# Last image's first four blocks summed on TensorE behind the routing product, and the third image's two late blocks added by VectorE

## Chip, cores and metric

The kernel runs on the 8 cores of one Trainium2 chip. Every core works on its own four images and none talks to another. The metric is the device time in microseconds of the slowest core.

## What is computed

The input is 32 images of 128 channels and 32x32 pixels. Cut to what matters here:

```python
x = x + conv3x3(group_norm(x))                     # layer 0
t = to_tokens(x)                                   # 1024 tokens of 128 channels
a = layernorm(t)                                   # attention block on cosines of a, 16 heads of 8
x1 = layernorm(a + attention(a) @ w_comb.T + b_comb)
h = relu((cos(x1[..., :8]) * cos(ry)) @ w1.T + b1) # 512 hidden
t = t + layernorm(x1 + h @ w2.T + b2)
u = layernorm(t)                                   # mixture of 8 experts, 2 chosen per token
p = softmax(u @ router_w + router_b); gates = top2(p) / sum(top2(p))
t = t + sum_e gates[e] * (u @ expert_w[e] + expert_b[e])
x = from_tokens(t)
```

The part that this case is about is the last two lines. For each block of 128 tokens there are eight products `u @ expert_w[e]`, each scaled by its gate, and their sum is added to `t`. At the end the tokens are turned back to channels by pixels.

## The kernel before

All work is written for each engine by hand, in program order, with semaphores. A core takes its four images (0 to 3) through stages that overlap in steps. In a step the attention of one image sets the beat (64 groups), and "jobs" of the other images stand between the groups by tables of (group, stage, kind, i, j). Each job is a product of TensorE (PE) into one PSUM bank, followed by a "take" that VectorE (DVE) or ScalarE (ACT) makes from the bank.

The last step has no attention. There is only the rest of image 2 ("late experts", blocks 6 and 7, and its output) and the second half of image 3, called `half1`. Image 3 has 8 blocks of 128 tokens: blocks 0 to 3 are `half0`, whose gates are known when the last step begins, and blocks 4 to 7 go through the whole chain in it. `drain_schedule` gives PE's order in this step. The same entries, sorted by their group number, give DVE's and ACT's order of takes; `taker_of` says who takes. There are seven banks, and a job waits until the take of the job seven places before it is done. The chain of `half1` in the step is:

- attention output (`combine_pair`), feature cosines on DVE, `features`, `hidden` (four products, ACT takes them), `project_pair` (two jobs, DVE adds `x1_bias`, which GpSimd (POOL) makes by `scale_x1` and `bias_x1`, L1071 and L1077);
- two more layer norms on DVE, with their `rstd` from POOL, up to L1310 `image<-product`;
- `turn_tokens` (L836 on PE, ACT takes, L1004), `route` (L892), `split_normed3` on DVE (L1514, L1515), ranking and gates on DVE, `turn_gates` (L873, DVE copies `gates_t`, L1617), `expert_bias`;
- per block two `expert` jobs (j is the half of the eight experts, three products of 128x512 f16 each, L783). The take scales four experts' products by their gates, as one instruction of DVE (L1627) or four of ACT (L999).

How the eight scaled shares of a block are summed differs. For blocks 4 to 7 DVE adds the two halves (L1634) and PE adds `x2` and the four rest by products with the identity (`image_block`, L845 and L848). For blocks 0 to 3, and for image 2's blocks 6 and 7, POOL adds them in `mix` (L1094 to L1097: additions of 512, 256, 128 and 128 columns), and PE then turns blocks 0 to 3 together (`image`, L840). `warm` jobs are products that only keep PE busy.

Of the kernel before, what the change touches and what calls it, by code (L numbers as in the profile page):

```python
# [134 lines left out]

def last_schedule():
# [15 lines left out]
def drain_schedule():  # L152
# [19 lines left out]
    jobs += [(11, "half1", "turn_gates", 1, 0), (13, "half1", "expert_bias", 1, 0)] + experts((14, 13))  # L172
    jobs += [(14, "half1", "image_block", 4, 0)] + experts((14, 14)) + [(14, "half1", "image_block", 5, 0)]
    jobs += experts((14, 15)) + [(14, "half1", "image", 0, 0)] + [(14, "half1", "image_block", blk, 0) for blk in (6, 7)]
# [8 lines left out]
ACT_EXPERTS = ((2, 0), (2, 1), (3, 0), (3, 1), (4, 0), (5, 0), (6, 0), (7, 0))  # L183
# [30 lines left out]
IN_PARTS = ("conv", "combine", "project")  # L214
# [4 lines left out]
def is_whole(kind, i, j):  # L219

    parts = {"warm": 2, "conv": len(CONV_PARTS[i % 2]) - 1, "combine": 2, "project": len(PROJECT_PARTS) - 1}
    return j == parts.get(kind, j + 1) - 1
# [74 lines left out]
def conv_hybrid(nc, x, conv_w, conv_b, group_mean, identity, theta, ry, w_comb, b_comb, w1, b1, w2, b2,  # L297
                g1, beta1, g2, beta2, router_w, router_b, expert_w, expert_b, earlier, out):
    ctx = ExitStack()
    with ctx:  # L300
# [3 lines left out]
        def sem(name):  # L304
# [124 lines left out]
                         hidden=hidden_last, gated=probs[:, 4:6, :].rearrange("p n (j t) -> p n j t", j=2),  # L429
                         normed3_halves=turned[:], gates_unscaled=gates_unscaled_last[:], **by_block)  # L430
        gated_by_block = probs[:, 0:4, :].rearrange("p b (e c) -> p b e c", c=C)
        image_out_last = padded[:].rearrange("p n r w -> p (n r w)")[:, 0:2 * TOKENS].bitcast(F32)
# [134 lines left out]
        def _(sp):  # L567
# [45 lines left out]
            def step_program(step, phase, stages):  # L613
# [9 lines left out]
                if "half1" in stages:  # L623
                    for columns, *which in ((slice(0, HALF), "image", 0, 0), (slice(HALF, HALF + 2 * C), "image_block", 5, 0),
                                            (slice(HALF + 2 * C, TOKENS), "image_block", 7, 0)):
                        wait_taken(sp, stages, base, where, *which)
                        sp.dma_start(out[LAST, :, columns], image_out_last[:, columns]).then_inc(last_stored, 16)
# [30 lines left out]
        def _(pe):  # L658
# [133 lines left out]
            def job(step, stages, base, where, stage, kind, i, j, number):  # L792
# [44 lines left out]
                elif kind == "image":  # L837
                    pe.wait_ge(mixed_ready, BLOCKS * at + BLOCKS // 2)
                    for n in range(4):
                        last = nc.tensor.transpose(to[:, 128 * n:128 * (n + 1)], tiles.x2[:, n, :], ident[:])  # L840
                elif kind == "image_block":
# [5 lines left out]
                    for e in range(EXPERTS // 2):  # L847
                        last = nc.tensor.matmul(to[:, 0:128], gated_by_block[:, i % 4, e, :], ident[:], start=False,  # L848
                                                stop=(e == EXPERTS // 2 - 1))
# [29 lines left out]
                elif kind in ("project", "project_pair"):  # L879
                    taken("hidden", i, CHUNKS - 1)  # L880
                    per_job = 2 * CHUNKS if kind == "project_pair" else CHUNKS
                    first = 2 * j if kind == "project_pair" else 0
                    for m in range(per_job * j, per_job * (j + 1)):
                        n, chunk = m // CHUNKS, m % CHUNKS
                        last = whole_product(to[:, 128 * (n - first):128 * (n - first + 1)], 128, tiles.hidden[:, chunk, 128 * n:128 * (n + 1)],
# [82 lines left out]
        def _(act):  # L968
# [9 lines left out]
            def take(stages, base, kind, i, j, number):  # L978
# [12 lines left out]
                elif kind == "expert":  # L991
                    act.wait_ge(gate_parts_ready, done_of(LAST, i // 4))
                    if i < BLOCKS // 2 and j == 0:

                        act.wait_ge(mixed_ready, BLOCKS * LAST + i - 1)
                    for e in range(4):
                        to = gated_by_block[:, i % 4, 4 * j + e, :] if i >= BLOCKS // 2 \
                            else own_last.gated[:, i % 2, j, C * e:C * (e + 1)]
                        last = nc.scalar.activation(to, frm[:, C * e:C * (e + 1)], ACT.Copy, scale=gates_unscaled_last[:, i, 4 * j + e:4 * j + e + 1])  # L999
# [28 lines left out]
        def _(pool):  # L1028
# [58 lines left out]
            def mix(at, stages, base, where, blk, kind="expert"):  # L1087

                tiles = of(at)
                if kind == "expert":  # L1090
                    wait_taken(pool, stages, base, where, "expert_bias", blk // 4, 0)
                wait_taken(pool, stages, base, where, kind, blk, 1)
# [23 lines left out]
            def step_program(step, phase, stages):  # L1116
# [69 lines left out]
                if "half1" in stages:  # L1186
# [11 lines left out]
                    for blk in range(1, 4):  # L1198
                        mix(LAST, stages, base, where, blk)
# [10 lines left out]
        def _(dve):  # L1210
# [331 lines left out]

            def turn_image(at, half):
# [8 lines left out]
            def take(step, phase, stages, base, where, stage, kind, i, j, number):  # L1552
# [24 lines left out]
                elif kind == "expert" and j == 0 and not (is_last(at) and (i < 2 or i >= BLOCKS // 2)):  # L1577
# [44 lines left out]
                elif kind == "expert":  # L1622
# [7 lines left out]
                    if is_last(at) and i >= BLOCKS // 2 and j == 1:  # L1630
# [52 lines left out]
            def step_program(step, phase, stages):  # L1683
# [18 lines left out]
                for group in range(GROUPS):  # L1702
# [17 lines left out]
                    if "tail" in stages and group == (6 if "half1" in stages else 4):  # L1720
                        if "half1" in stages:
                            turn_image(step + OFFSET["tail"], 0)
# [327 lines left out]
```

## Time and profile before

| | us |
|---|---|
| median of 3 runs | 620.47 (620.26 to 621.8) |
| the profiled execution, slowest core | 620.46 |
| its span on core 0 (first to last instruction) | 618.7 |
| spans of the 8 cores | 614.4 to 618.7 |
| mean granted TensorE clock of core 0 | 0.978 |
| PE, DVE, ACT, POOL busy on core 0 | 558.2, 431.6, 502.0, 203.8 |

Times in the profile count from the first instruction of the core. A busy time is what the engine spent in instructions; the last step begins near 564 and ends with the last store. The granted clock is a share of full speed: 1.00 is 2.4 GHz and 0.50 is 1.2 GHz.

### The profile page before, as it was taken

What the parts mean: (1) busy time and instruction counts of PE and PEld (TensorE: products, weight loads), DVE (VectorE), ACT (ScalarE), POOL (GpSimd) and SP (SyncE); (2) the same over time, 40 slices, a digit from 0 to 9 for tenths busy, and PEclk for the clock granted to TensorE, in tenths of its full rate; (3) what the DMA queues carried; (4) which work ended last, traced back from release to release, by engine and by line L of the source; (5) the groups of instructions that cost most, each with busy time, mean ns of one, the idle gap of its engine ahead of it and who ended that gap; (6) DMA issues with size and microseconds to landing.
All of it is one profiled execution on the core that took longest, in us unless ns stands there. A gap on an engine that the chain in (4) does not pass through costs nothing.

```text
span 618.7 us, 11957 instructions; the slowest of 8 cores (614.4 to 618.7 us)
## 1 busy us (share of the span) xinstructions
PE 558.2 (90%) x4778; PEld 189.8 (31%) x4788; DVE 431.6 (70%) x1124; ACT 502.0 (81%) x576; POOL 203.8 (33%) x254
## 2 busy tenths in 40 slices
PE   4997899799989999999989989999799888888777
PEld 1441232233223333323313322232233222323434
DVE  5586766887964787776657777656635686576886
ACT  0029998989999988999999989999888998686124
POOL 4000001215136024046852231348303223253761
PEclk7899999999999999999999999999999999899889
DMA  7010000003410000141120000411200000000021
GB/s 171 13 34 2 1 2 6 30 1 108 136 69 2 2 2 0 23 146 39 66 38 1 2 1 10 138 61 56 49 1 2 1 1 1 1 2 1 4 31 35
DMA packets 23800, 19.92 MB, mean 32 GB/s; under 512 B 14736, under 2 KB 16344, under 8 KB 23744
## 3 DMA queue, kind: packets, MB, share of 16 engines
q1 hardware_dynamic: 21456, 18.23, 10.5%
q10 hardware_dynamic: 2288, 0.92, 0.7%
q8 instruction: 38, 0.62, 0.4%
q14 instruction: 18, 0.15, 0.1%
HBM read 10.68 MB, written 8.39 MB: 31 GB/s over the span
## 4 chain that ended last, share of the span: by engine, by line
PE 50%; ACT 23%; DVE 21%; POOL 2%; issue 2%; DMA 2%; DVEq 0%; POOLq 0%
ACT probs L1019 23%; PE sums_acc L775 19%; PE scores L754 7%; PE bank L783 6%; PE bank L679 6%; PE bank L788 4%; PE scores L783 2%; PE scores L664 2%; DVE block_stats L1299 2%; DVE hidden L1627 1%; POOL rstd L1057 1%; DMA sums<-in_conv_w 1%; DVE context L1531 1%; PE sums_acc L679 1%; DVE sums L1522 1%
## 5 line engine op out<-in xcount | busy, mean ns | idle before, releaser
L1019 ACT ACTIVATE probs<-scores 128x1024 f32<-128x1024 f32 x512 | 482.8, 1054 | 66.0 <-PE scores L754 63.6
L775 PE MATMUL sums_acc<-probs,values 128*32 128x512 f32 x2048 | 268.3, 606 | 1.9 <-DVE sums L1522 1.6
L754 PE MATMUL scores<-keys_queries 32*128 32x512 f16 x1024 | 101.4, 386 | 24.6 <-ACT probs L1019 22.2
L1055 POOL TENSOR_TENSOR variance<-token_stats,eps 128x4 f32<-128x4 f32 (+1 forms) x35 | 10.5, 301 | 244.0 <-DVE token_stats L1302 243.8
L754 PEld LDWEIGHTS scores<-keys_queries 32*128 32x128 f16 x1024 | 25.8, 91 | 148.8 <-ACT probs L1019 110.8
L775 PEld LDWEIGHTS sums_acc<-probs,values 128*32 128x32 f32 x2048 | 43.5, 108 | 71.4 <-issue 64.4
L1094 POOL TENSOR_TENSOR hidden<-hidden 128x512 f32<-128x512 f32 x24 | 30.9, 1289 | 69.9 <-DVE x L1620 43.4
L679 PE MATMUL bank<-padded,w_conv 128*128 128x512 f16 x189 | 47.2, 392 | 1.5 <-DVE padded L1293 1.5
L1627 DVE TENSOR_TENSOR hidden<-bank,gates_unscaled 128x512 f32<-128x512 f32 x44 | 30.2, 687 | 21.8 <-PE bank L788 21.7
L788 PE MATMUL bank<-w_expert,normed 128*32 128x512 f16 x528 | 37.2, 385 | 5.6 <-DVE hidden L1627 3.3
L1057 POOL TENSOR_TENSOR rstd<-variance,minus_half 128x4 f32<-128x4 f32 (+1 forms) x35 | 34.2, 977 | 2.7
L783 PEld LDWEIGHTS bank<-w_project,hidden 128*128 128x128 f32 x192 | 22.9, 191 | 16.9 <-issue 11.7
L783 PE MATMUL bank<-w_project,hidden 128*128 128x128 f32 x192 | 26.7, 286 | 0.0
L788 PEld LDWEIGHTS bank<-w_expert,normed 128*32 128x32 f16 x528 | 14.2, 97 | 40.3 <-DVE hidden L1627 19.6
L679 PEld LDWEIGHTS bank<-padded,w_conv 128*128 128x128 f16 x189 | 16.9, 99 | 27.5 <-issue 11.1
L1605 DVE TENSOR_SCALAR hidden<-bank,bias_hidden 128x512 f32<-128x512 f32 x24 | 17.9, 746 | 7.5 <-PE bank L788 7.1
L1522 DVE STREAM_TRANSPOSE sums<-sums_acc 128x512 f32<-128x512 f32 x16 | 11.4, 714 | 14.5 <-PE sums_acc L775 14.5
L1310 DVE TENSOR_SCALAR normed<-attended,token_stats,rstd 128x128 f32<-128x128 f32 x48 | 17.2, 415 | 5.5 <-POOL rstd L1057 5.4
L1608 DVE TENSOR_TENSOR attended<-bank,x_bias 128x512 f32<-128x512 f32 x6 | 4.1, 691 | 20.8 <-PE bank L783 20.8
L1095 POOL TENSOR_TENSOR hidden<-hidden 128x256 f32<-128x256 f32 x24 | 18.0, 748 | 1.9
L664 PE MATMUL scores<-warm 128*128 128x512 bf16 x59 | 16.4, 444 | 1.6 <-POOL eps L1033 1.6
L1310 DVE TENSOR_SCALAR normed_of<-tokens_of,token_stats,rstd 128x128 f32<-128x128 f32 x40 | 13.2, 391 | 4.4 <-POOL rstd L1057 4.3
(282 smaller groups left out, 669.2 us busy)
## 6 DMA issues: line engine op xcount, KB each, us to landing
key_rows<-turned SPq DMA_DIRECT2D x12, 256.0 KB
query_rows<-turned SPq DMA_DIRECT2D x12, 256.0 KB
keys_queries<-key_rows SPq DMA_DIRECT2D x12, 256.0 KB
keys_queries<-query_rows SPq DMA_DIRECT2D x12, 256.0 KB
image<-in_x SPq DMA_DIRECT2D x3, 512.0 KB, 3.6
out_image<-image_out SPq DMA_DIRECT2D x48, 32.0 KB, 2.0
sums<-in_conv_w SPq DMA_DIRECT2D x1, 576.0 KB, 6.6
image<-in_x SPq DMA_DIRECT2D x2, 256.0 KB, 4.1
```

Of the source, the lines that this page charges most:

```text
L664: nc.tensor.matmul(to, warm[:, 0:128], warm[:], start=True, stop=True)
L679: last = nc.tensor.matmul(to[:, :], w_conv[:, of_weight, tap, :], padded[:, of_data, row:row + SIDE // 2, tap % 3:tap % 3 + SIDE], start=( ...
L754: last = nc.tensor.matmul(scores[pair % 3][:, head % 2 * HALF:(head % 2 + 1) * HALF], keys[rows, quad, 128 * blk:128 * (blk + 1)], queries ...
L775: last = nc.tensor.matmul(sums_acc[STRIP * head:STRIP * (head + 1), :], values[:, blk, 8 * (quad // 2) + 2 * head + quad % 2, :], probs[:, ...
L783: return nc.tensor.matmul(to[0:rows, :], weights, data, start=start, stop=stop)
L788: last = nc.tensor.matmul(to[first:first + STRIP, :], weights[:, first:first + STRIP], data, start=start, stop=stop)
L1019: nc.scalar.activation(probs[:, at % RING, :], scores[at % 3][:, :], ACT.Exp, scale=SCORE_SCALE).then_inc(probs_ready, 1)
L1057: nc.gpsimd.tensor_tensor(rstd[:, layer, blocks], variance[:, layer, blocks], minus_half[:, blocks], ALU.pow).then_inc(rstd_ready[layer], 1)
L1094: link(nc.gpsimd.tensor_tensor(pair[:, 0, :], pair[:, 0, :], pair[:, 1, :], ALU.add))
L1095: link(nc.gpsimd.tensor_tensor(pair[:, 0, 0:256], pair[:, 0, 0:256], pair[:, 0, 256:512], ALU.add))
L1310: last = nc.vector.tensor_scalar(target[:, blk, :], source[:, blk, :], token_stats[:, layer, blk, 0:1], rstd[:, layer, blk:blk + 1], ALU.s ...
L1627: last = nc.vector.tensor_tensor(shares, by_token, tiles.gates_unscaled[:, i, 4 * j:4 * j + 4].unsqueeze(2).broadcast_to([128, 4, C]), ALU ...
```

## The change

1. `mix` is dropped from POOL in the last step: six blocks, 24 instructions. Only `mix` of earlier steps stays.
2. Image 2's blocks 6 and 7 are summed by DVE with the same four additions each (`mix_late`).
3. Image 3's blocks 0 to 3 are scaled by ACT alone, into a tile of its own (`gated_first`, the storage of the keys and queries), and summed on PE: `image` becomes four parts of nine products each (`x2` and eight shares, each against the identity), directly behind `route`. ACT's take of `image` has group 13, behind three experts of group 12.
4. Block 4 (`UNADDED`) is no longer halved by DVE; PE adds its eight shares.
5. The `warm` jobs go from 21, 6 and 24 products to 16, 2 and none. The expert jobs of blocks 2 and 3 are as before ahead of `turn_tokens`.
6. `project_pair` waits for each chunk of `hidden` by itself instead of for the last.
7. The four `image_block` jobs stand at the end, behind all experts.

```diff
@@ drain_schedule
-    jobs += experts((2, 0), (3, 1), (5, 2), (5, 3)) + warm(21)
-    jobs += [(4, "half1", "features", 1, 0)] + [(5, "half1", "hidden", 1, n) for n in range(CHUNKS)] + warm(6)
+    jobs += experts((2, 0), (2, 1), (2, 2), (2, 3)) + warm(16)
+    jobs += [(4, "half1", "features", 1, 0)] + [(5, "half1", "hidden", 1, n) for n in range(CHUNKS)] + warm(2)
     jobs += [(6 + n, "half1", "project_pair", 1, n) for n in range(2)]
-    jobs += experts((8, 4), (8, 5), (11, 6), (11, 7)) + warm(24)
+    jobs += experts((8, 4), (8, 5), (8, 6), (8, 7))
     jobs += [(9, "half1", "turn_tokens", 1, 0), (10, "half1", "route", 1, 0)]
+    jobs += [(13, "half1", "image", 0, n) for n in range(4)]
     jobs += experts((12, 8), (12, 9), (12, 10), (14, 11), (12, 12))
...
@@ job, on PE
                 elif kind == "image":
-                    pe.wait_ge(mixed_ready, BLOCKS * at + BLOCKS // 2)
-                    for n in range(4):
-                        last = nc.tensor.transpose(to[:, 128 * n:128 * (n + 1)], tiles.x2[:, n, :], ident[:])
+                    taken("expert_bias", 0, 0)
+                    taken("expert", j, 1)
+                    part = to[:, 128 * j:128 * (j + 1)]
+                    nc.tensor.matmul(part, tiles.x2[:, j, :], ident[:], start=True, stop=False)
+                    for e in range(EXPERTS):
+                        last = nc.tensor.matmul(part, gated_first[:, j, e, :], ident[:], start=False, stop=(e == EXPERTS - 1))
...
-                    for e in range(EXPERTS // 2):
+                    shares = EXPERTS if i == UNADDED else EXPERTS // 2
+                    for e in range(shares):
...
@@ job, project_pair
+                            if n == j == 0:
+                                taken("hidden", i, chunk)
...
@@ step_program, on POOL
-                    for blk in LATE_EXPERTS:
-                        mix(LAST - 1, stages, base, where, blk, "late_expert")
-                    mix(LAST, stages, base, where, 0)
                     scale_x1(LAST, 1)
                     bias_x1(LAST, 1)
...
-                    for blk in range(1, 4):
-                        mix(LAST, stages, base, where, blk)
@@ on DVE, called in group 6 ahead of turn_image
+            def mix_late(made, blk):
+                made("late_expert", blk, 1)
+                pair = own.gated[:, blk % 2, :, :]
+                link(nc.vector.tensor_tensor(pair[:, 0, :], pair[:, 0, :], pair[:, 1, :], ALU.add))
+                link(nc.vector.tensor_tensor(pair[:, 0, 0:256], pair[:, 0, 0:256], pair[:, 0, 256:512], ALU.add))
+                link(nc.vector.tensor_tensor(pair[:, 0, 0:128], pair[:, 0, 0:128], pair[:, 0, 128:256], ALU.add))
+                nc.vector.tensor_tensor(own.x2[:, blk, :], own.x2[:, blk, :], pair[:, 0, 0:128], ALU.add).then_inc(mixed_ready, 1)
```

The order on PE from the experts of block 2 on, in the kernel before. `turned` is the normalised input of the experts, `image` the tokens to be turned, `product` is `x2` of image 3, `probs` holds scaled shares of blocks 4 to 7.

```order
L664 MATMUL sums_acc<-warm 128x512 x24
L836 MATMUL scores<-ident,image 128x128 x4
L892 MATMUL scores<-layer,w_router 32x128 x4
L783 MATMUL scores<-w_expert,turned 128x512 x12
L783 MATMUL bank<-w_expert,turned 128x512 x3
L873 MATMUL scores<-ident,gate_parts 96x128
```

The same place after the change. `keys_queries` is the storage of the shares of blocks 0 to 3.

```order
L840 MATMUL scores<-ident,image 128x128 x4
L906 MATMUL scores<-layer,w_router 32x128 x4
L845 MATMUL scores<-ident,product 128x128
L847 MATMUL scores<-ident,keys_queries 128x128 x8
...
L787 MATMUL scores<-w_expert,turned 128x512 x9
L787 MATMUL bank<-w_expert,turned 128x512 x3
L787 MATMUL scores<-w_expert,turned 128x512 x3
L881 MATMUL scores<-ident,gate_parts 96x128
```

The pair of rows L845 and L847 stands there four times: 36 products have moved in between `route` and the 15 products of the experts that stand ahead of `turn_gates`.

The order on DVE between the features and the first take of `project_pair` before. `tokens_of` is the attention output plus what is added to it.

```order
L1310 TENSOR_SCALAR normed_of<-tokens_of,token_stats,rstd 128x128 x4
L1627 TENSOR_TENSOR probs<-scores,gates_unscaled_last 128x512 x2
L1549 STREAM_TRANSPOSE image_out<-x 128x512 x2
L1599 TENSOR_TENSOR tokens_of<-scores,scratch 128x256
L1299 BN_STATS block_stats<-tokens_of 128x6 x2
```

And after, where `hidden` holds the shares of image 2:

```order
L1314 TENSOR_SCALAR normed_of<-tokens_of,token_stats,rstd 128x128 x4
L1551 TENSOR_TENSOR hidden<-hidden 128x512
L1552 TENSOR_TENSOR hidden<-hidden 128x256
L1553 TENSOR_TENSOR hidden<-hidden 128x128
L1554 TENSOR_TENSOR x<-x,hidden 128x128
...
L1562 STREAM_TRANSPOSE image_out<-x 128x512 x2
L1612 TENSOR_TENSOR tokens_of<-scores,scratch 128x256
```

The four additions stand there twice, once for each late block, ahead of the take of `project_pair`; the takes of block 1's experts have left DVE.

The order on ACT from the take of `turn_tokens` on, before (`layer` is the turned tokens, `padded` the output image of image 3):

```order
L1004 ACTIVATE layer<-scores 128x512
L976 ACTIVATE weight<-below 128x32
L999 ACTIVATE probs<-scores,gates_unscaled_last 128x128 x4
L999 ACTIVATE probs<-bank,gates_unscaled_last 128x128 x4
L999 ACTIVATE probs<-scores,gates_unscaled_last 128x128 x8
L999 ACTIVATE probs<-bank,gates_unscaled_last 128x128 x4
L1001 ACTIVATE padded<-scores 128x128
```

The same place on ACT after the change:

```order
L1014 ACTIVATE layer<-scores 128x512
L990 ACTIVATE weight<-below 128x32
L1009 ACTIVATE probs<-scores,gates_unscaled_last 128x128 x12
L1014 ACTIVATE padded<-scores 128x512
L1009 ACTIVATE probs<-scores,gates_unscaled_last 128x128 x4
L1011 ACTIVATE padded<-bank 128x128
```

The take of `image` (128x512 into `padded`) now stands behind the takes of blocks 4, 5 and 6. Its bank is the one that `expert_bias` of blocks 4 to 7 uses next, seven jobs later.

## Rows read from the trace of the kernel before

**Rows 1.** The chain that ended last, in order of time: start, length, what.

```profile
584.20 4.46 PE scores L783 x32
...
588.76 0.44 DVE tokens_of L1599
...
597.64 0.45 PE scores L836 x2
...
601.35 5.15 PE scores L783 x12
...
607.24 0.22 DVE gates_t L1617
...
610.08 0.89 PE scores L848 x8
...
612.74 0.65 PE bank L783 x3
...
616.09 0.28 ACT padded L1001
```

**Rows 2.** Timeline of DVE: start, busy, engine and line, operation, idle before it.

```profile
571.52 1.19 DVE L1333 TENSOR_TENSOR feature_angle<-tokens_of,token_stats 128x32 f32<-128x32 f32 x1
...
579.52 0.38 DVE L1359 COPY feature_stack<-feature_part 128x96 bf16<-128x96 bf16 x3
...
580.80 2.14 DVE L1310 TENSOR_SCALAR normed_of<-tokens_of,token_stats,rstd 128x128 f32<-128x128 f32 x4
...
584.07 1.28 DVE L1549 STREAM_TRANSPOSE image_out<-x 128x512 f32<-128x512 f32 x2
587.34 0.42 DVE L1599 TENSOR_TENSOR tokens_of<-scores,scratch 128x256 f32<-128x256 f32 x1 [1.99 <-POOL scratch L1077]
...
590.51 0.43 DVE L1318 TENSOR_TENSOR halves<-halves,gain 128x256 f32<-128x256 f32 x1
...
595.50 2.08 DVE L1310 TENSOR_SCALAR image<-product,token_stats,rstd 128x128 f32<-128x128 f32 x2 [0.61 <-POOL rstd L1057]
...
608.12 0.69 DVE L1634 TENSOR_TENSOR probs<-probs 128x512 f32<-128x512 f32 x1
608.73 0.74 DVE L1620 SCALAR_TENSOR_TENSOR product<-scores,unscale,product 128x512 f32<-128x512 f32 x1
```

**Rows 3.** Timeline of POOL.

```profile
571.40 1.27 POOL L1094 TENSOR_TENSOR hidden<-hidden 128x512 f32<-128x512 f32 x1
...
584.69 1.27 POOL L1071 TENSOR_TENSOR normed_of<-normed_of,gain 128x512 f32<-128x512 f32 x1
...
595.43 1.27 POOL L1094 TENSOR_TENSOR probs<-probs 128x512 f32<-128x512 f32 x1
```

**Rows 4.** DVE in the step before, while POOL is quiet.

```profile
504.50 0.19 DVE L1333 TENSOR_TENSOR feature_angle<-tokens_of,token_stats 128x32 f32<-128x32 f32 x1
504.73 0.19 DVE L1335 TENSOR_TENSOR feature_angle<-feature_angle,rstd 128x32 f32<-128x32 f32 x1
...
506.66 1.12 DVE L1310 TENSOR_SCALAR normed_of<-tokens_of,token_stats,rstd 128x128 f32<-128x128 f32 x4
```

**Rows 5.** Timeline of PE: route, and the gates' bias.

```profile
598.86 0.43 PE L892 MATMUL scores<-layer,w_router 128*32 128x128 f32 x8 [0.78 <-ACT layer L1004]
...
607.61 0.38 PE L783 MATMUL scores<-bias_expert,gates_t 96*128 96x512 f16 x1 [0.41 <-DVE gates_t L1617]
```

**Rows 6.** Timeline of ACT: takes of experts, and of a whole bank.

```profile
606.88 2.17 ACT L999 ACTIVATE probs<-scores,gates_unscaled_last 128x128 f32<-128x128 f32 x8 [2.45 <-DVE gate_parts L1499]
...
613.86 0.60 ACT L1004 ACTIVATE padded<-scores 128x512 f32<-128x512 f32 x1 [0.81 <-PE scores L840]
```

**Rows 7.** Busy time by stretch: PE, PEld, DVE, ACT, POOL, then granted clock, DMA.

```profile
596.00:600.00 4.00, 1.50 (x14) 0.67 (x12) 2.84 (x3) 0.60 (x1) 3.69 (x6) 0.93 0.11 16
600.00:604.00 4.00, 2.65 (x7) 1.01 (x8) 3.72 (x12) 1.86 (x8) 1.89 (x3) 0.50 0.00 0
604.00:608.00 4.00, 3.58 (x12) 1.16 (x10) 3.34 (x9) 1.55 (x7) 2.99 (x4) 0.72 0.01 2
```

More of the change, by code:

```diff
@@ L182 @@
 ACT_TAKES = ("late_expert", "hidden", "turn_tokens", "image", "image_block")
[L183 removed]
+ACT_EXPERTS = tuple((blk, j) for blk in range(4) for j in range(2)) + ((4, 0), (5, 0), (6, 0), (7, 0))
 HALF_PARTS = (
@@ L623, in step_program @@
                 if "half1" in stages:
-                    for columns, *which in ((slice(0, HALF), "image", 0, 0), (slice(HALF, HALF + 2 * C), "image_block", 5, 0),
+                    for columns, *which in ((slice(0, HALF), "image", 0, 3), (slice(HALF, HALF + 2 * C), "image_block", 5, 0),
                                             (slice(HALF + 2 * C, TOKENS), "image_block", 7, 0)):
@@ L878, in job @@
                                      feature_t[:, i * HALF:(i + 1) * HALF], True, True)
-                elif kind in ("project", "project_pair"):
+                elif kind == "project_pair":
+                    for n in range(2):
+                        for chunk in range(CHUNKS):
+                            if n == j == 0:
+                                taken("hidden", i, chunk)
+                            block = 128 * (2 * j + n)
+                            last = whole_product(to[:, 128 * n:128 * (n + 1)], 128, tiles.hidden[:, chunk, block:block + 128],
+                                                 w_project[:, chunk, :], chunk == 0, chunk == CHUNKS - 1)
+                elif kind == "project":
                     taken("hidden", i, CHUNKS - 1)
-                    per_job = 2 * CHUNKS if kind == "project_pair" else CHUNKS
-                    first = 2 * j if kind == "project_pair" else 0
-                    for m in range(per_job * j, per_job * (j + 1)):
+                    for m in range(CHUNKS * j, CHUNKS * (j + 1)):
                         n, chunk = m // CHUNKS, m % CHUNKS
-                        last = whole_product(to[:, 128 * (n - first):128 * (n - first + 1)], 128, tiles.hidden[:, chunk, 128 * n:128 * (n + 1)],
+                        last = whole_product(to[:, 128 * n:128 * (n + 1)], 128, tiles.hidden[:, chunk, 128 * n:128 * (n + 1)],
                                          w_project[:, chunk, :], chunk == 0, chunk == CHUNKS - 1)
@@ L1085, in add_x2, with mix @@
                                         ALU.add).then_inc(x2_ready, 1)
-            def mix(at, stages, base, where, blk, kind="expert"):
+            def mix(at, stages, base, where, blk):
                 tiles = of(at)
-                if kind == "expert":
-                    wait_taken(pool, stages, base, where, "expert_bias", blk // 4, 0)
-                wait_taken(pool, stages, base, where, kind, blk, 1)
+                wait_taken(pool, stages, base, where, "expert_bias", blk // 4, 0)
+                wait_taken(pool, stages, base, where, "expert", blk, 1)
                 pair = tiles.gated[:, blk % 2, :, :]
@@ L1576, in take @@
                     before_that(x1_bias_ready, 2 * at + (i + 1))
-                elif kind == "expert" and j == 0 and not (is_last(at) and (i < 2 or i >= BLOCKS // 2)):
+                elif kind == "expert" and j == 0 and not is_last(at):
                     before_that(mixed_ready, BLOCKS * at + (i - 1))
@@ L1721, in step_program @@
                         if "half1" in stages:
+                            for blk in LATE_EXPERTS:
+                                mix_late(made, blk)
                             turn_image(step + OFFSET["tail"], 0)
```

24 lines of the change are left out of this document (11 added, 13 removed).

## The prediction

> **What bounds the kernel now.** The change touches only the last step, so I read the chain that ended last from 570 us on, then the timeline of each engine there, then the granted clock by stretch. Each core does the same work; core 0 is the slowest, and its span of 618.7 us stands 1.8 us under the time of that execution (620.46), which is the median of the runs (620.47). Sums are made on the span of core 0.
>
> The reader should see four places in the chain [rows 1]. Up to about 588.8 it runs over the features, `hidden` and `project_pair`; the second `project_pair` take of DVE starts at 588.76, set by PE's product. From there to 597.64 it is DVE's layer norms. Then `turn_tokens`, `route` and the split of the tokens on DVE; PE waits for it until 601.35 [rows 1]. From there PE is the bound: 12 expert products take 5.15 us at half clock. The gates come back at 607.24, and the rest is experts and block sums until ACT ends at 616.37 (616.09 + 0.28) [rows 1]. The store of the output makes the other 2.3 us to 618.7.
>
> A second thing to see is what POOL does to DVE. DVE's L1333 takes 1.19 us from 571.52 to 572.71 [rows 2] while POOL adds 512 columns from 571.40 to 572.67 [rows 3]; with POOL quiet the same instruction takes 0.19 [rows 4]. So DVE stands while POOL has the memory, and POOL's `mix` costs DVE time on the chain. The change takes all of this `mix` away.
>
> **The change part by part.** I follow one core's times through the new order.
>
> *Features.* From L1333 to the end of L1359 is 8.38 us, 571.52 to 579.90 [rows 2]. Undisturbed the 20 short instructions ahead of L1359 come every 0.23 us at most (504.50 to 504.73) [rows 4], about 0.22 on average as I take it, so 4.4 + 0.38 = 4.8 us: the stack of features is ready near 576.3, 3.6 us earlier. The turn of the features and its copy keep their distance (0.9 us from 579.90 to L1310 at 580.80 [rows 2]), so L1310 x4 starts near 577.2 and takes 1.12 [rows 4] instead of 2.14: it ends at 578.3 instead of 582.94.
>
> *What now stands ahead of the `project_pair` take.* The two blocks of `mix_late`: 512 columns at 0.69 and 256 at 0.43 [rows 2], and two of 128, which no row shows; from these two prices I extrapolate 0.30 each (bounds 0.19 from the smallest instruction and 0.43). With the gaps this is 1.84 a block, 3.7 for both. POOL's `scale_x1` and `bias_x1` start at this very moment, when L1310 has ended, and are 1.27 each by the row of L1071 [rows 3]. DVE's additions read two tiles of memory as L1333 does, so I let them stand for each other: 2.5 us more. Then `turn_image`, 1.3 [rows 2]. The first take is at 578.3 + 3.7 + 2.5 + 1.3 = 585.9, against 587.34 now, where it waits for POOL [rows 2]. PE isn't late for it: the products take 4.46 us [rows 1] from about 579 on, even at half clock not past 586.5. The second take followed after its 1.2 us of statistics and then a short wait, at 588.76; now it follows at 587.1. Gain 1.6. The bounds: with no hindrance by POOL the take would be set by PE, near 584.6, a gain of 4.1.
>
> *Layer norms.* The same work, except that L1310 x2 at 595.50 took 2.08 under POOL's `mix` [rows 2, 3]; alone it is half of 1.12, 0.56 [rows 4]. Gain 1.5.
>
> *`turn_tokens` and `route`.* PE has done blocks 2 and 3 near 587, or later at half clock, and nothing until the first pair of tokens near 593.3, since the 24 `warm` products are gone. Before, PE was busy for 1.50 us of the 4 us to 600, and the clock was granted at 0.50 after it [rows 7]. So I expect the low level here. The second pair (0.45 us) [rows 1] and `route` (0.43) [rows 5] double at most: loss 0.9. `route` ends at 599.29 now (598.86 + 0.43) and at 599.3 - 1.6 - 1.5 + 0.9 = 597.1 after.
>
> *The four blocks on PE.* Four products against the identity (8 passes) take 0.89 us at full clock [rows 1], so one is 0.222, and 36 are 8.0 us. They need nothing from the split, so PE has no wait behind `route`. But the clock: the stream of experts began at 601.35 [rows 1] in the low level; the stretch 604 to 608 has 0.72 [rows 7], which puts the rise at 606.24 (2.24 us at 0.5, the rest at 1.0), 4.9 us into the stream. The new stream begins with `route` at about 596.2, so the rise is near 601.1, 4.0 us into the sums, which costs 2.0. Bounds: no low level at all, 0; a rise 6.5 us into the stream (what a low stretch of the trace lasted, 599.4 to 606.24, being 6.8 [rows 7]), 2.8. The sums end at 597.1 + 8.0 + 2.0 = 607.1. Call this I.
>
> *The experts and the gates.* 15 products at 0.217 (3 in 0.65) [rows 1] end at I + 3.25. The gates, which DVE has had ready long ago (near 601.5: nothing waits for the split and the ranking any more), come through. Now PE would start `expert_bias` 0.6 us later, as now. But its bank is that of `image`, which ACT empties after the experts of block 6: ACT starts those at I + 3.35, needs 1.1 (half of 2.17) and 0.6 for `image` [rows 6], so `expert_bias` starts at I + 5.15, 1.3 later. This wait is new.
>
> *The end.* The bias product is 0.22. DVE then takes it (0.74) and block 5 with its addition (0.69 and 0.69) [rows 2], until I + 7.5, while PE does the last 9 products (1.95) until I + 7.3. PE's sum of block 4 waits for block 5's bank and starts at I + 7.65; nine products are 2.0, and the three other blocks 1.11 each, so PE ends at I + 13.0 and ACT at I + 13.25. DVE stays ahead of this, with 1.4 us per block.
>
> *Sum.* Now from the end of `route` to ACT's end: 616.37 - 599.29 = 17.1. After: 8.0 + 2.0 + 13.25 = 23.25, so 6.15 more. PE's own work there rises by 8.4 (8.0 and 0.9 for block 4, less about 0.5 for the four turns of L840); waits and low clock together give 2.3 of it back, as PE no longer stands for the split of the tokens. Less 2.2 from the part ahead: the end moves by +3.9. Span 618.7 + 3.9 = 622.6; time **624.4 us**. In words: the chain in front gets shorter because DVE is free of POOL, and PE gets more new work in the tail than that.
>
> **The rivals.**
>
> A. *The forecast*: PE, not DVE, is the bound behind `route`, some of it at half clock. For it: the PE work of the tail adds up to 18.8 us at full clock, which is more than the 17.1 that the whole stretch takes now. Chance 0.60, own range 622.0 to 626.5.
>
> B. *The clock stays up* or is back before the sums begin, since PE runs sooner behind `project_pair`. Then 0.9 and 2.0 fall away: +1.0, 621.5. Against it: PE is idle for some 6 us. Chance 0.14.
>
> C. *Not slower*: POOL's two instructions don't hold DVE's additions, as the two would meet only once. Then the second take of `project_pair` is at 584.6, and 2.5 us are won; PE's idle stretch also shrinks to under 4 us, and if the clock stays high for that, 2.9 more: 3.9 - 5.4 = -1.5, 618.9. It decides where DVE loses less than about 1 us there and the clock holds. Against it: POOL held L1333 for all of its 1.27 us [rows 2, 3]. The Trainium skill's page "SBUF — State Buffer", section "Who interferes with whom", says that a VectorE instruction with two SBUF inputs and a GpSimd instruction that reads SBUF block each other for the whole instruction, whoever comes second; by it this rival doesn't happen. Chance 0.10, together with smaller mishaps in my favour.
>
> D. *The sums don't lift the clock*. If a stream of small f32 products didn't bring the clock up, all 8.0 us would be 16.0, and the experts behind them would pay for 4.9 us more at half speed, 2.5: +3.9 - 2.0 + 8.0 + 2.5 = +12.4, 632.9. The Trainium skill's page "TensorE: Matmul & The Clock Gate", section "Part 4: PE-mode transpose", states that in transpose mode the full clock doesn't engage, since it doesn't count as busy in the same way. Against it: these are plain products, and the 32 f32 passes of `project_pair` took 4.46 us [rows 1], 0.139 each, between the 0.111 of the high level (0.89 for 8) and twice that, so a stream of such products has seen the clock rise. Chance 0.04.
>
> E. Another new wait in the tail, between ACT, DVE and the seven banks, of 1 us or more on top: 625.5 to 628. Chance 0.12.
>
> **How the numbers follow.** The range reaches from B less a little to E: 620.8 to 626.9. Under 620.8 lie C and a part of B, above lie D and a part of E, about 2 in 10. A change of under 0.3% (1.9 us) is what a measurement of this kernel can't tell from none. B lies within it, C half within it and half below. So slower 0.77, within 0.16, faster 0.07.
>
> **What would show it.** L1337 (the old L1333) near 0.2 us, and the feature stack near 576.3. The first `project_pair` take near 586, directly behind `turn_image`, with no wait for POOL. The turned tokens and `route` at a granted clock of 0.50. `route` ending near 597. L845 and L847 behind it for some 10 us, at 0.44 a product and then 0.22. `turn_gates` waiting for PE, not for the gates. A wait of about 1.9 us of PE ahead of `expert_bias`, ended by ACT's take of `image`. The prediction is wrong if the clock is high at `route`, if DVE's additions pass without POOL's hold, or if the tail behind the sums is much off 13 us.

## The result and the profile after

The changed kernel is slower: the ratio of its runs to those of the kernel before is 1.0034 (95% interval 1.0025 to 1.0043). On 620.4 us that is 2.1 us (1.6 to 2.7). Its runs lie between 621.27 and 623.58 us, without those that were disturbed on one die or both, which are left out of all ratios here.

The profiled execution took 621.72 us; its span is 619.9 us on core 7, and 617.3 to 619.9 us over the cores. Core 7 is also a good core for a comparison, since in both profiles it starts the cosines of the features at the same moment (569.5). Its span was 618.0 before, so it lost 1.9 us, close to the 2.1 that were measured. The rows below are of core 7 in both kernels.

DVE before, core 7 (start, busy, engine and line, operation, idle before it):

```profile
569.51 1.19 DVE L1333 TENSOR_TENSOR feature_angle<-tokens_of,token_stats 128x32 f32<-128x32 f32 x1
...
577.49 0.38 DVE L1359 COPY feature_stack<-feature_part 128x96 bf16<-128x96 bf16 x3
...
586.25 0.42 DVE L1599 TENSOR_TENSOR tokens_of<-scores,scratch 128x256 f32<-128x256 f32 x1 [2.94 <-PE scores L783]
588.04 0.42 DVE L1599 TENSOR_TENSOR tokens_of<-scores,scratch 128x256 f32<-128x256 f32 x1 [0.56 <-PE scores L783]
...
594.78 2.08 DVE L1310 TENSOR_SCALAR image<-product,token_stats,rstd 128x128 f32<-128x128 f32 x2 [0.61 <-POOL rstd L1057]
```

DVE after, core 7. These answer to [rows 2]:

```profile
569.50 0.19 DVE L1337 TENSOR_TENSOR feature_angle<-tokens_of,token_stats 128x32 f32<-128x32 f32 x1 [0.45 <-POOL rstd L1067]
...
573.96 0.38 DVE L1363 COPY feature_stack<-feature_part 128x96 bf16<-128x96 bf16 x3
...
576.27 0.69 DVE L1551 TENSOR_TENSOR hidden<-hidden 128x512 f32<-128x512 f32 x1
576.99 1.38 DVE L1552 TENSOR_TENSOR hidden<-hidden 128x256 f32<-128x256 f32 x1
578.40 1.25 DVE L1553 TENSOR_TENSOR hidden<-hidden 128x128 f32<-128x128 f32 x1
579.68 0.29 DVE L1554 TENSOR_TENSOR x<-x,hidden 128x128 f32<-128x128 f32 x1
...
583.94 0.39 DVE L1612 TENSOR_TENSOR tokens_of<-scores,scratch 128x256 f32<-128x256 f32 x1
...
590.73 0.60 DVE L1314 TENSOR_SCALAR image<-product,token_stats,rstd 128x128 f32<-128x128 f32 x2 [0.60 <-POOL rstd L1067]
```

The features are 3.5 us sooner (573.96 against 577.49), the second `project_pair` take 4.1 us (583.94 against 588.04), and the last layer norm ends 5.5 us sooner (591.33 against 596.86). This half of the change is a large gain.

PE before, core 7, around the features and from `route` on:

```profile
578.01 0.39 PE L867 MATMUL scores<-ident_bf,feature_stack 128*72 128x128 bf16 x4 [2.94 <-DVE feature_stack L1359]
...
580.66 2.77 PE L664 MATMUL sums_acc<-warm 128*128 128x512 bf16 x6
...
598.13 0.43 PE L892 MATMUL scores<-layer,w_router 128*32 128x128 f32 x8 [0.78 <-ACT layer L1004]
600.62 5.26 PE L783 MATMUL scores<-w_expert,turned 128*128 128x512 f16 x12 [2.07 <-DVE turned L1515]
...
606.37 0.22 PE L873 MATMUL scores<-ident,gate_parts 128*96 128x128 f16 x1
```

PE after, core 7. These answer to [rows 5] and to the PE rows of [rows 1]:

```profile
574.48 0.39 PE L875 MATMUL scores<-ident_bf,feature_stack 128*72 128x128 bf16 x4 [0.44 <-DVE feature_stack L1363]
...
592.86 0.66 PE L906 MATMUL scores<-layer,w_router 128*32 128x128 f32 x8 [0.78 <-ACT layer L1014]
593.44 0.80 PE L845 MATMUL scores<-ident,product 128*128 128x128 f32 x2
594.03 3.62 PE L847 MATMUL scores<-ident,keys_queries 128*128 128x128 f32 x16
...
602.22 1.95 PE L847 MATMUL scores<-ident,keys_queries 128*128 128x128 f32 x16
604.01 2.11 PE L787 MATMUL scores<-w_expert,turned 128*128 128x512 f16 x9
...
607.25 0.22 PE L881 MATMUL scores<-ident,gate_parts 128*96 128x128 f16 x1
609.17 0.38 PE L787 MATMUL scores<-bias_expert,gates_t 96*128 96x512 f16 x1 [1.71 <-ACT padded L1014]
...
616.30 1.06 PE L856 MATMUL scores<-ident,probs 128*128 128x128 f32 x8
```

`route` ends 5.0 us sooner (593.52 against 598.56). Then the sums of blocks 0 to 3 hold PE for 10.6 us, the first block at 0.43 us a product (8 products in 16 passes, 594.03 to 597.44) and the last at 0.22 (602.22 to 604.01). The gates' products start 0.9 us later than before. The bias starts 2.2 us later than before (609.17 against 606.99), after a wait of 1.71 us that ACT's take of `image` into `padded` ends. ACT ends at 617.68.

The first rows show one more gain. Before, PE stood 2.94 us ahead of the turn of the features, and on core 7 the granted clock was 0.50 from 578.4 to 585.3: through `hidden`, the six warm products (2.77 us, 1.46 in experiments 6 and 7) and the first 2.0 us of the `project_pair` product, which starts at 583.22. One stretch of it, core 7 before (PE, PEld, DVE, ACT, POOL, granted clock, DMA):

```profile
580.00:584.00 4.00, 4.00 (x13) 2.03 (x11) 3.31 (x5) 2.05 (x4) 3.69 (x6) 0.50 0.01 4
```

After the change PE stands 0.44 us there, since the features are ready sooner, and the clock stays at 1.00 up to the experts of block 3. This holds on every core: before, each had a low stretch ahead of the first take of `project_pair` or through it, of 3.4 us on cores 0, 3, 4 and 6 and of 6.8 on the others; after, none has.

The clock after, core 7 (PE, PEld, DVE, ACT, POOL, granted clock, DMA), answering to [rows 7]:

```profile
588.00:592.00 4.00, 1.27 (x4) 0.58 (x4) 2.62 (x10) 0.00 (x0) 1.39 (x3) 0.54 0.36 55
592.00:596.00 4.00, 3.22 (x21) 2.79 (x21) 3.05 (x10) 0.83 (x2) 0.00 (x0) 0.50 0.17 26
596.00:600.00 4.00, 4.00 (x27) 4.00 (x27) 1.92 (x9) 0.00 (x0) 0.00 (x0) 0.68 0.01 2
600.00:604.00 4.00, 4.00 (x38) 4.00 (x37) 0.00 (x0) 0.00 (x0) 0.00 (x0) 1.00 0.00 0
```

The low level covers the turn of the tokens, `route` and the sums up to 598.6 (0.68 in the third stretch is 2.6 us of low clock). And who waited for whom from 604 on (us in total, times, longest):

```profile
DVE gates_t L1630 <- PE scores L881: 9.3, 1, 9.3
...
PE scores L787 <- ACT padded L1014: 1.7, 1, 1.7
```

DVE has the gates ready at 598.2 and stands 9.3 us until PE turns them. That is the change in one row: the bound has moved from DVE, freed of POOL, to PE.

### The profile page after: what moved, and what is told of

It reads as the page before. It is cut to its first block, busy times and chain, and to the rows that moved or that the text cites. A ratio compares the mean times of both kernels' runs of the same rounds, so it can differ in the third digit from the quotient of the medians.

```text
span 619.9 us, 12051 instructions; the slowest of 8 cores (617.3 to 619.9 us)
## 1 busy us (share of the span) xinstructions
PE 558.9 (90%) x4831; PEld 196.1 (32%) x4831; DVE 425.5 (69%) x1127; ACT 506.4 (82%) x592; POOL 185.1 (30%) x230
## 4 chain that ended last, share of the span: by engine, by line
PE 51%; ACT 24%; DVE 20%; POOL 2%; issue 2%; DMA 2%; DVEq 0%; POOLq 0%
ACT probs L1029 23%; PE sums_acc L779 19%; PE scores L758 7%; PE bank L787 6%; PE bank L683 6%; PE bank L792 4%; PE scores L668 2%; DVE block_stats L1303 2%; PE scores L847 1%; PE scores L787 1%; POOL rstd L1067 1%; DVE hidden L1640 1%; DMA sums<-in_conv_w 1%; DVE context L1535 1%; PE sums_acc L683 1%
## 5 line engine op out<-in xcount | busy, mean ns | idle before, releaser
L1065 POOL TENSOR_TENSOR variance<-token_stats,eps 128x4 f32<-128x4 f32 (+1 forms) x35 | 10.6, 302 | 246.0 <-DVE token_stats L1306 245.7
L758 PEld LDWEIGHTS scores<-keys_queries 32*128 32x128 f16 x1024 | 25.8, 91 | 148.2 <-ACT probs L1029 110.6
L1103 POOL TENSOR_TENSOR hidden<-hidden 128x512 f32<-128x512 f32 x22 | 28.4, 1289 | 68.7 <-DVE x L1633 43.4
L1314 DVE TENSOR_SCALAR normed<-attended,token_stats,rstd 128x128 f32<-128x128 f32 x48 | 17.2, 415 | 5.4 <-POOL rstd L1067 5.4
L1104 POOL TENSOR_TENSOR hidden<-hidden 128x256 f32<-128x256 f32 x22 | 16.4, 743 | 1.7
L1120 POOL TENSOR_TENSOR normed_of<-normed_of,bias_combine 128x512 f32<-128x512 f32 x8 | 10.3, 1288 | 16.5 <-DVE halves L1447 16.1
```

The costliest lines, as they stand in the source:

```text
L758: last = nc.tensor.matmul(scores[pair % 3][:, head % 2 * HALF:(head % 2 + 1) * HALF], keys[rows, quad, 128 * blk:128 * (blk + 1)], queries ...
L1103: link(nc.gpsimd.tensor_tensor(pair[:, 0, :], pair[:, 0, :], pair[:, 1, :], ALU.add))
L1314: last = nc.vector.tensor_scalar(target[:, blk, :], source[:, blk, :], token_stats[:, layer, blk, 0:1], rstd[:, layer, blk:blk + 1], ALU.s ...
```

## The experiments

All ratios are to the kernel before. The changed kernel stands at 1.0034. The cores enter the last step at different moments, so where cores of two profiles are compared, "behind the cosines" means counted from the first instruction of the features' cosines (L1333 before, L1337 after) on the same core.

**1. ACT's take of `image` ahead of the others.**

```diff
-    jobs += [(13, "half1", "image", 0, n) for n in range(4)]
+    jobs += [(12, "half1", "image", 0, n) for n in range(4)]
```

> The changed kernel with one number altered: ACT's take of image stands ahead of the takes of blocks 4, 5 and 6, not behind them. My theory: the wait of PE ahead of expert_bias (1.71 us after the change) falls to the 0.4 us that the copy of the gates needs, block 4 can start 1.15 us sooner, and the kernel is 1.1 us shorter than the changed one: about 621.4 where before is 620.4. Rival: the tail is set by DVE's takes of blocks 5, 6 and 7; then the wait goes and nothing is gained, 622.5.

Measured: 1.0010 (0.9999 to 1.0020), 1.5 us less than the changed kernel by the ratios (1.1 expected). PE on core 7:

```profile
608.63 0.22 PE L881 MATMUL scores<-ident,gate_parts 128*96 128x128 f16 x1
609.26 0.38 PE L787 MATMUL scores<-bias_expert,gates_t 96*128 96x512 f16 x1 [0.41 <-DVE gates_t L1630]
```

The wait is 0.41 instead of 1.71 us and DVE's copy ends it. The theory holds, and the new wait between ACT's order and a bank is a good half of the 2.1 us that the change loses.

**2. The 24 warm products put back ahead of `turn_tokens`.**

```diff
-    jobs += experts((8, 4), (8, 5), (8, 6), (8, 7))
+    jobs += experts((8, 4), (8, 5), (8, 6), (8, 7)) + warm(24)
```

> The changed kernel with the 24 warm products put back between the experts of block 3 and turn_tokens. They fill PE's 6.2 us of waiting. My theory: the granted clock is then 1.00 from turn_tokens on; the second turn, route and the sums lose 0.24, 0.23 and 2.6 us: 3.1 us shorter than the changed kernel, about 619.4 where before is 620.4. Rival: the clock falls anyway behind them, as it did before at 599.4, and stays low through the sums: no gain or a loss, 622.5 or more.

Measured: 1.0031 (1.0017 to 1.0045), no difference from the changed kernel. My theory fell, the rival held. The slowest core, 2, and then core 4 of the same execution:

```profile
590.00:595.00 5.00, 2.55 (x18) 1.74 (x18) 3.10 (x12) 0.60 (x1) 0.90 (x2) 0.77 0.35 52
595.00:600.00 5.00, 5.00 (x27) 5.00 (x27) 3.26 (x14) 0.23 (x1) 0.00 (x0) 0.54 0.01 2
600.00:605.00 5.00, 5.00 (x46) 4.87 (x46) 0.00 (x0) 0.00 (x0) 0.00 (x0) 1.00 0.02 3
```

```profile
590.00:595.00 5.00, 2.83 (x26) 2.21 (x27) 3.10 (x12) 0.61 (x2) 0.90 (x2) 1.00 0.31 46
595.00:600.00 5.00, 5.00 (x47) 5.00 (x47) 3.01 (x12) 0.22 (x1) 0.00 (x0) 1.00 0.02 5
```

The warm products end near 590. The turn of the tokens and `route` with their gaps follow, and the clock falls in them or just behind, in the sums, on seven of the eight cores. On core 2 it is low up to 599.6, through 5.7 us of the sums; core 4 kept it, and its span is 617.5 against 620.7 of core 2. Of these 3.2 us 0.35 are core 4's earlier start of the cosines, so the low clock costs core 2 2.9 us, about what I took. Warm products ahead of the gaps shorten the low stretch on most cores: it is 3.4 us on five and 6.8 on cores 2 and 7, after the change 10.2 on seven and 6.8 on one. On the mean of the cores this saves 0.9 us behind the cosines. But the two slowest take 48.2 us from the cosines to ACT's end, against 48.5 for the slowest after the change, and the slowest of eight cores sets the time.

**3. The late blocks' additions and the turn of image 2 behind the gates.**

```diff
-                            for blk in LATE_EXPERTS:
-                                mix_late(made, blk)
-                            turn_image(step + OFFSET["tail"], 0)
...
                         finish_half(1, group, made)
+                        if group == 11:
+                            for blk in LATE_EXPERTS:
+                                mix_late(made, blk)
+                            for half in range(2):
+                                turn_image(step + OFFSET["tail"], half)
```

> The changed kernel with the two late blocks' additions and the turn of image 2 moved on DVE from ahead of the project_pair take to behind the gates, where DVE waits 9.3 us for PE. My theory: project_pair is then bound by PE, its second take comes 1.6 us sooner, and so does everything up to the sums. If the clock comes back at a fixed distance from the start of the stream, the kernel gains the whole 1.6 us (620.9 where before is 620.4); if it comes back at the same instant as now, half of it is paid back at low clock, 0.8 us (621.7). Rival: the store of image 2, which now starts near 603 and takes 10.7 us, ends last or holds the last stores up; then no gain or a loss.

Measured: 0.9995 (0.9976 to 1.0014), 2.4 us less than the changed kernel. DVE on the slowest core, 6:

```profile
580.08 0.42 DVE L1612 TENSOR_TENSOR tokens_of<-scores,scratch 128x256 f32<-128x256 f32 x1 [3.50 <-PE scores L787]
581.87 0.42 DVE L1612 TENSOR_TENSOR tokens_of<-scores,scratch 128x256 f32<-128x256 f32 x1 [0.56 <-PE scores L787]
...
595.99 0.68 DVE L1551 TENSOR_TENSOR hidden<-hidden 128x512 f32<-128x512 f32 x1
```

`project_pair` is now set by PE: the second take comes 12.1 us behind the cosines (core 6 starts them at 569.74), against 14.4 on core 7 after the change. That is 2.3 us sooner, where I had expected 1.6. The additions start at 595.99 in DVE's waiting time, and the store of image 2 ends at 611.1, ahead of the last. Behind the cosines of these two cores the low clock ends 2.9 us sooner and ACT 2.6 us sooner, so nothing of the gain was paid back at low clock. In the changed kernel the additions and the turn of image 2 ahead of `project_pair` were on the path.

With DVE out of the way another part of the change shows. In experiment 6, where PE sets the take too, but with the kernel before's six warm products and its wait for the last chunk of `hidden`, the second take comes 13.3 us behind the cosines. So items 5 and 6 of the change save 1.1 us there; in the changed kernel, where DVE comes to the second take only 14.4 us behind the cosines, these rows show no gain from them.

**4. The sums of blocks 0 to 3 ahead of `turn_tokens`.**

```diff
-    jobs += experts((8, 4), (8, 5), (8, 6), (8, 7))
+    jobs += experts((8, 4), (8, 5), (8, 6), (8, 7))
+    jobs += [(9, "half1", "image", 0, n) for n in range(4)]
     jobs += [(9, "half1", "turn_tokens", 1, 0), (10, "half1", "route", 1, 0)]
-    jobs += [(13, "half1", "image", 0, n) for n in range(4)]
```

> The changed kernel with the 36 products of image moved from behind route to ahead of turn_tokens, into the 6.2 us that PE waits there. My theory, that PE's work behind route is what makes the change slow: the sums run at full clock, 8.0 us, delay turn_tokens by 0.7 us, and the 10.7 us between route and the experts go down to the 1 us that the split needs. Then the gates bound the tail. Gain about 11 us on the changed kernel: 611.5 where before is 620.4. Rival: DVE's chain and ACT's takes are close behind PE in the tail, or the clock falls while PE waits for the split, so that no more than 5 us come: 617.5.

Measured: 0.9899 (0.9871 to 0.9927): 8.4 us less than the changed kernel and 6.3 us less than the kernel before. PE on the slowest core, 4:

```profile
590.53 1.95 PE L847 MATMUL scores<-ident,keys_queries 128*128 128x128 f32 x16
592.32 0.60 PE L840 MATMUL scores<-ident,image 128*128 128x128 f32 x4
593.75 0.43 PE L906 MATMUL scores<-layer,w_router 128*32 128x128 f32 x8 [0.83 <-ACT layer L1014]
594.94 2.10 PE L787 MATMUL scores<-w_expert,turned 128*128 128x512 f16 x9 [0.76 <-DVE turned L1519]
...
599.23 0.23 PE L881 MATMUL scores<-ident,gate_parts 128*96 128x128 f16 x1 [0.90 <-DVE gate_parts L1503]
```

The same 36 products now run at full clock in 8.0 us while DVE norms, `route` is 0.6 us later behind the cosines, the experts start 1.2 us behind `route`'s start, and the gates come from DVE again. The core's clock was 1.00 throughout this stretch. I had expected 11 us. Behind the cosines (core 4 starts them at 569.82), PE turns the gates 8.3 us sooner than on core 7 after the change, since it now waits 0.90 us for DVE to make them, and the wait for `image` is gone, which makes the tail 1.3 us shorter (599.23 to 608.37, 9.1 us, against 10.4). That is 9.6 us on these two cores; the ratio rests on four runs, and its interval is 1.7 us wide either way. So PE's products are out of the way and DVE's gates are the next bound. Which term of the 11 us was too large stays open. Of the kernels that keep the whole result this is the fastest.

**5. The 32 products of shares left out.**

```diff
-                    nc.tensor.matmul(part, tiles.x2[:, j, :], ident[:], start=True, stop=False)
-                    for e in range(EXPERTS):
-                        last = nc.tensor.matmul(part, gated_first[:, j, e, :], ident[:], start=False, stop=(e == EXPERTS - 1))
+                    last = nc.tensor.matmul(part, tiles.x2[:, j, :], ident[:], start=True, stop=True)
```

> The changed kernel with the 32 products of shares left out of blocks 0 to 3: only x2 goes through the identity, so the experts' part of these blocks is missing from the output. All else, the freed POOL, the additions on DVE and the order, is the same. My theory, that these products set the time behind route: PE then waits for the split as before the change, the experts begin near 593.9 instead of 604.2 on the scale of core 7, run at half clock (15 products, 6.4 us instead of 3.25), and all of it ends 7 us sooner: about 615.5 where before is 620.4. Rival: the tail is bound by the gates and the banks between ACT and DVE, and no more than 3 us come: 619.5.

Measured: 0.9919 (0.9906 to 0.9932), 615.5 us, 7.1 us less than the changed kernel. PE at the gates' bias, on the slowest core, 5, and then on core 0 of the same execution:

```profile
602.41 0.38 PE L787 MATMUL scores<-bias_expert,gates_t 96*128 96x512 f16 x1 [1.71 <-ACT padded L1012]
```

```profile
600.88 0.38 PE L787 MATMUL scores<-bias_expert,gates_t 96*128 96x512 f16 x1 [2.60 <-ACT padded L1012]
```

7.1 us is what 32 products cost at full clock (32 x 0.222), and on core 5 that is how it comes about: PE has no wait behind `route`, the experts start 25.8 us behind the cosines and take the low clock in place of the sums, and PE turns the gates 30.7 us behind the cosines, against 37.8 on core 7 after the change. The sum came out as expected, two of its terms did not: the experts start 1.4 us later than I gave (593.9, which is 24.4 us behind the cosines of core 7), and their 15 products take 4.9 us, not 6.4. Core 0 shows the next bound. Its clock came back sooner and PE turned the gates 29.8 us behind the cosines, but then it waited 2.60 us, and the bias starts 32.6 us behind the cosines on both cores. What holds it is ACT, whose takes of blocks 4 to 6 start with DVE's gates (28.8 us behind the cosines on core 0) and stand ahead of the take of `image`. So the products on PE are worth 7 us of the changed kernel, and DVE's gates with ACT's order stand directly behind them as a bound.

**6. The six additions left out of POOL and put nowhere.** `mix` of blocks 6 and 7 of image 2 and of blocks 0 to 3 of image 3 is taken out of the kernel before, with the waits for it.

```diff
-                    for blk in LATE_EXPERTS:
-                        mix(LAST - 1, stages, base, where, blk, "late_expert")
-                    mix(LAST, stages, base, where, 0)
...
-                    for blk in range(1, 4):
-                        mix(LAST, stages, base, where, blk)
```

> The kernel before with the six additions of blocks in the last step left out of POOL and put nowhere, so the experts' part of image 2's blocks 6 and 7 and of image 3's blocks 0 to 3 is missing from the output. My theory, that POOL holds DVE: features 3.6 us sooner, the last layer norm 1.5, the split 1.3 and the gates 1.3. PE's experts start with the split, 6.4 us sooner if PE and its warm products don't become the bound ahead of project_pair; they set the end: about 614.5 where before is 620.4. Rival: nothing but POOL's x1_bias is in the way and DVE's slow instructions are its own: 618 at best.

Measured: 0.9863 (0.9848 to 0.9878), 8.5 us less than before; 5.9 were expected. PE on the slowest core, 7:

```profile
594.47 3.00 PE L783 MATMUL scores<-w_expert,turned 128*128 128x512 f16 x12 [0.76 <-DVE turned L1508]
...
598.76 0.23 PE L874 MATMUL scores<-ident,gate_parts 128*96 128x128 f16 x1 [0.26 <-DVE gate_parts L1492]
```

Core 7 starts the cosines at 571.12 here and at 569.51 before, so by the profile's times the experts start 6.15 us sooner (594.47 against 600.62), but behind the cosines 7.8 us sooner. Core 0, from which I had worked out 6.4, is the nearer one: 6.5 us. The difference between the two cores is their low stretch ahead of `project_pair` in the kernel before, which is gone here on all cores. The 12 products take 3.00 us instead of 5.26; the clock stays up in them, with PE's wait for the split at 0.76 us instead of 2.07. Part of this is taken up by waits for ACT (0.23) and for the gates (0.26): from the experts' start to ACT's end the tail is 1.4 us shorter. POOL's adding costs the kernel before 8.5 us, though none of its additions stands in the chain that ended last on any of the eight cores.

**7. The late blocks alone moved to DVE.** The kernel before with `mix_late` as in the change; POOL makes `x1_bias` first and then adds block 0.

```diff
-                    for blk in LATE_EXPERTS:
-                        mix(LAST - 1, stages, base, where, blk, "late_expert")
-                    mix(LAST, stages, base, where, 0)
                     scale_x1(LAST, 1)
                     bias_x1(LAST, 1)
+                    pool.wait_ge(mixed_ready, BLOCKS * LAST)
+                    mix(LAST, stages, base, where, 0)
...
                         if "half1" in stages:
+                            for blk in LATE_EXPERTS:
+                                mix_late(made, blk)
                             turn_image(step + OFFSET["tail"], 0)
```

> The kernel before with one part of the change alone: image 2's two late blocks are added by DVE ahead of the turn of image 2; POOL adds the first block of image 3 behind x1_bias and the others as before. My theory: the features come 3.6 us sooner, DVE's 3.7 us of additions and POOL's hold of them take it back ahead of project_pair; the layer norms, the split and the gates stay slow under POOL. So no change within 1 us: 620.4. Rival: what the change gained came from this part, 2 us or more: under 618.5.

Measured: 0.9963 (0.9949 to 0.9976), 2.3 us less than before. My expectation missed: the rival's 2 us are there. DVE and POOL on the slowest core, 5:

```profile
577.93 1.28 DVE L1635 TENSOR_TENSOR probs<-scores,gates_unscaled_last 128x512 f32<-128x512 f32 x2
579.13 0.78 DVE L1546 TENSOR_TENSOR hidden<-hidden 128x512 f32<-128x512 f32 x1
579.95 1.37 DVE L1547 TENSOR_TENSOR hidden<-hidden 128x256 f32<-128x256 f32 x1
581.35 0.29 DVE L1548 TENSOR_TENSOR hidden<-hidden 128x128 f32<-128x128 f32 x1
...
593.49 2.07 DVE L1309 TENSOR_SCALAR image<-product,token_stats,rstd 128x128 f32<-128x128 f32 x2 [0.60 <-POOL rstd L1057]
```

```profile
578.09 1.27 POOL L1071 TENSOR_TENSOR normed_of<-normed_of,gain 128x512 f32<-128x512 f32 x1 [7.44 <-DVE normed_of L1309]
579.44 1.60 POOL L1077 TENSOR_TENSOR scratch<-normed_of,offset_bias 128x512 f32<-128x512 f32 x1
```

POOL's first instruction now mostly meets DVE's takes from PSUM, which ran unhindered (1.28 us for two), and only its second holds one addition (1.37 instead of 0.43). The second take of `project_pair` comes 15.2 us behind the cosines, against 17.2 on core 0 and 18.5 on core 7 before, and here too no core has a low clock ahead of it. The later layer norm (2.07) stays as slow as before, as expected. So of the two parts of the change this one gains 2.3 us, and everything else together loses 4.4. Block 4's sum on PE and the new place of the `image_block` jobs (items 4 and 7) weren't tested by themselves.

## Why the prediction was right, and where its steps were off

The direction, the bound and the mechanism of rival A came true; the size was 2.1 us against 3.9. Point by point, on core 7:

- *Features, 3.6 us sooner.* 3.5. Right, and L1337 takes 0.19.
- *The additions ahead of `project_pair`, 6.2 us with POOL's hold.* 5.4 (576.27 to 581.68). The hold was mis-sized: two additions took 1.38 and 1.25 us where alone they take 0.43 and 0.29, 1.9 us in all and not 2.5. The two engines meet for only part of POOL's first instruction, which itself took longer beside L1551 (1.65 us, against 1.27 in experiment 3). The price of a 128-column addition, extrapolated at 0.30, is 0.29.
- *The second take of `project_pair` 1.6 us sooner.* 4.1. This is the step that failed. One part is DVE's own: from the cosines to this take I had 15.58 us and it took 14.44, which is 1.1 us, by the hold and the gaps above. The rest, 1.3 us, is the kernel before: I read the wait for `project_pair` on core 0 alone, where the take came 17.2 us behind the cosines. On core 7 it came at 18.5, because the low clock began at 578.4 there, and on core 0 only at 582.3, behind `hidden`. DVE waited 2.94 and 0.56 us for PE, so there was more to gain. The slowest core before and the slowest after are not the same one. That 4.1 is also the gain that the prediction gives for the case without POOL's hold is chance, since POOL did hold DVE.
- *The last layer norm 1.5 us.* 1.5 (2.08 against 0.60).
- *Half clock at the turn and `route`, a loss of 0.9.* The low level came, but neither instruction doubled: 0.69 against 0.44 and 0.66 against 0.43, so 0.5.
- *The sums 8.0 us and 2.0 for the clock, from 597.1.* 10.6 us, from 593.4. The stream ran low until 598.6, 5.1 us of it, so 2.6 and not 2.0.
- *`expert_bias` at I + 5.15, ACT's end at I + 13.25.* With I = 604.17 the first comes at 609.17, 5.0, and the second at 617.68, 13.5. The new wait is 1.7 us against 1.9 expected, and experiment 1 confirms its cause.
- *Rivals.* B is undone: the clock didn't stay up. Experiment 2 shows on one core of eight what B would have been. C is undone, since POOL did hold DVE. D is undone: the clock rose to 1.00 in the stream of sums at 598.6. E didn't come: behind the bias PE's longest wait is 0.27 us.

The sum on core 7 is 5.0 us gained up to the end of `route` (2.2 predicted) and 7.0 lost behind it (6.1 predicted), about 2 us in all. The front was off by 2.8 us and the tail by 0.9, and the second miss took a part of the first back: that part of the agreement is luck. The direction isn't, since the loss behind `route` is larger than the gain ahead of it by either count.

## What to carry to other kernels

Price an engine's relief separately from the place where its work lands: taking 24 additions off POOL is worth 8.5 us here, and landing them on PE behind the routing product and on DVE ahead of `project_pair` costs more than that, while the same products on PE some 9 us earlier, in its wait for a layer norm, give 6.3 us of it. Where a warm stream bridges a wait, look for real work that could stand in its place. And read the waits of a stage on several cores, because the low-clock stretches fall differently on each and the slowest core changes with them.

## What the runs showed of the hardware

- POOL holds DVE's additions of two SBUF tiles while its own instruction runs, 0.95 us more on a 256-column addition (1.38 against 0.43) and on a 128-column one (1.25 against 0.29), but leaves DVE's takes from PSUM alone: in experiment 7 two of them ran in 1.28 us, 0.64 each, beside POOL's L1071. DVE can hold POOL as well: L1081 took 1.65 us beside L1551, and 1.27 without it.
- A low stretch of PE's clock can be long: on core 7 after the change it ran from 588.3 to 598.6, 10.2 us, of which PE was idle in the first two. Before, the stretches of core 0 were 3.4 and 6.8 us.
- With PE's wait ahead of the features' turn at 2.9 us, all eight cores had a low stretch ahead of or in `project_pair`; at 0.44 us, and in experiments 6 and 7 with no wait there, none had.
- Within one execution of the same program the clock fell on seven cores and stayed on the eighth (experiment 2). Why core 4 was spared is open.
